# A graph network on one core: the gathers of a quad are issued only when the quad ahead has landed

### Which function is being tuned?

```python
src = jnp.concatenate([edge_index[0], loops])
dst = jnp.concatenate([edge_index[1], loops])        # 100000 edges sorted by dst, 6250 nodes
for l in range(L):                                   # L = 2
    xn = _layernorm(x, ln1_g[l], ln1_b[l])
    ...
    q = (xp @ Wq[l] + bq[l]).reshape(n, H, HD)       # H = 8 heads of HD = 16
    k = (xp @ Wk[l] + bk[l]).reshape(n, H, HD)
    v = (xp @ Wv[l] + bv[l]).reshape(n, H, HD)
    att = jnp.einsum('ehd,ehd->eh', q[dst], k[src]) / scale
    ...
    ex = jnp.exp(att - m[dst])
    s = jax.ops.segment_sum(ex, dst, num_segments=n)
    alpha = ex / (s[dst] + 1e-16)
    msg = (v[src] * alpha[:, :, None]).reshape(-1, D)
    aggr = jax.ops.segment_sum(msg, dst, num_segments=n)
    x = x + (aggr @ Wo[l] + bo[l])
    h = jax.nn.gelu(_layernorm(x, ln2_g[l], ln2_b[l]) @ W1[l] + b1[l], approximate=False)
    x = x + (h @ W2[l] + b2[l])
```

### What was edited?

Ahead of a quad's gathers, and behind the two waits that POOL has already, POOL also waits until all four gathers of the quad before have landed, by the semaphore of that quad's slots. The first quad of each layer has no such wait. Nothing else is changed.

```diff
                     if slot == 0:
                         pool.wait_ge(Z.idx, (k0 // QUADS + i) * HALVES + half + 1)
+                    if not (first and r == 0):
+                        before = i * HALVES + (r - 1) // KV_QUADS + 1
+                        pool.wait_ge(Z.kv_in[(r - 1) % KV_QUADS], 16 * QUAD * (k0 // KV_QUADS + before))
                     pool.sem_inc(Z.turn, 1)
                     for j in range(QUAD):
                         n = slot * QUAD + j
```

### What does the profiler show before the change?

The page is one execution under the profiler, slowest core; times in us unless marked ns, Lnnn a source line. Parts: engine busy times, 40 slices in busy tenths (PEclk is TensorE's granted clock), DMA queues, the critical chain, the costliest instruction groups (busy, mean ns, idle before and its releaser), DMA issues.

```text
span 2867.0 us, 60152 instructions
## 1 busy us (share of the span) xinstructions
PE 2233.0 (78%) x14170; PEld 1814.4 (63%) x14171; DVE 2048.6 (71%) x6533; ACT 1628.2 (57%) x4235; POOL 1777.4 (62%) x1900
## 2 busy tenths in 40 slices
PE   4999977766677887888788886667778877777777
PEld 3999933345566666666666654555666666666665
DVE  5777768856677778777877764667777677777773
ACT  3767535554455666666566634555556666565552
POOL 5010035557777777777777713777777777777771
PEclk9999978779989999999999977899999999999998
DMA  6767613333334344433333312333333333333331
GB/s 156 230 205 230 191 52 115 94 98 104 104 104 119 108 119 119 119 118 116 118 113 114 116 39 83 104 105 104 112 113 111 112 112 112 110 106 111 113 111 37
DMA packets 188105, 334.11 MB, mean 117 GB/s; under 512 B 39604, under 2 KB 98298, under 8 KB 187851
## 3 DMA queue, kind: packets, MB, share of 16 engines
q0 software_dynamic: 82704, 223.04, 26.7%
q1 hardware_dynamic: 105017, 108.23, 12.5%
q10 hardware_dynamic: 130, 0.40, 0.0%
HBM read 295.96 MB, written 20.72 MB: 110 GB/s over the span
## 4 chain that ended last, share of the span: by engine, by line
POOL 34%; PE 22%; issue 19%; DVE 17%; DVEq 2%; DMA 2%; ACT 1%; SPq 1%; POOLq 0%; ACTq 0%
POOL arena L1746 34%; PE bank L838 8%; DVE aggregate L1873 3%; PE bank L843 2%; DVE arena L1901 2%; PE bank L1485 2%; PE bank L1834 2%; PE bank L1488 1%; PE bank L1486 1%; PE bank L1495 1%; DVE bn L1233 1%; PE bank L1130 1%; DVEq L1862 1%; PE bank L1113 1%; DMA arena<-kv_rows,idx_stage 1%
## 5 line engine op out<-in xcount | busy, mean ns | idle before, releaser
L1746 POOL DMA_INDIRECT arena<-kv_rows,idx_stage x1664 | 1602.3, 963 | 611.9 <-issue 497.0
L1834 PE MATMUL bank<-arena 128*128 128x136 f32 x3328 | 605.4, 315 | 266.4 <-DVE aggregate L1873 264.4
L1834 PEld LDWEIGHTS bank<-arena 128*128 128x128 f32 x3328 | 474.6, 204 | 384.4 <-DVE aggregate L1873 273.2
L1873 DVE TENSOR_TENSOR aggregate<-bank,aggregate 128x136 f32 x1664 | 494.4, 297 | 200.5 <-DVE aggregate L1873 100.8
L1825 PE MATMUL bank<-queries,arena 128*128 x3328 | 493.0, 295 | 121.7 <-DVE arena L1901 120.0
L1825 PEld LDWEIGHTS bank<-queries,arena 128*128 128x128 f32 x3328 | 444.3, 208 | 151.5 <-issue 150.6
L1767 ACT ACTIVATE arena<-iota_n,at_negdst 128x128 f32<-128x128 f32 x1664 | 527.7, 391 | 13.2 <-issue 9.9
L1901 DVE TENSOR_TENSOR arena<-bank,arena 128x512 f32<-128x512 f32 x416 | 285.9, 687 | 255.8 <-DMA arena<-kv_rows,idx_stage 168.8
L1791 ACT ACTIVATE arena<-arena 128x32 f32<-128x32 f32 x416 | 94.2, 226 | 633.3 <-DVE arena L1923 632.9
L1810 PE MATMUL bank<-ident,arena 128*128 128x128 f32 x1664 | 276.9, 293 | 74.5 <-ACT arena L1772 67.5
L1913 DVE TENSOR_REDUCE arena<-arena 128x32 f32<-128x512 f32 x416 | 285.4, 686 | 59.6 <-DVE arena L1901 50.2
(11 more groups left out here) (268 smaller groups left out, 2663.0 us busy)
## 6 DMA issues: line engine op xcount, KB each, us to landing
arena<-in_edge_attr_dram SPq DMA_DIRECT2D x248, 256.0 KB, 3.0
arena<-kv_rows,idx_stage POOLq DMA_INDIRECT x1664
kv_rows<-arena SPq DMA_DIRECT2D x24, 512.0 KB, 3.9
x_stream<-arena SPq DMA_DIRECT2D x24, 256.0 KB, 2.6
queries<-arena SPq DMA_DIRECT2D x24, 256.0 KB, 2.7
arena<-in_x_dram SPq DMA_DIRECT2D x12, 256.0 KB, 4.1
arena<-aggregate SPq DMA_DIRECT2D x12, 256.0 KB, 4.4
x_rows<-arena SPq DMA_DIRECT2D x12, 256.0 KB, 3.6
```

The source lines that it names most:

```text
L1746: pool.indirect_dma_start(kv[:, n, :], None, kv_dram[l], bass.IndirectOffsetOnAxis(idx_stage[:, half % 2, n:n + 1], 0)).then_inc(Z.kv_in[s ...
L1834: pe.matmul(sums_of(j), sel[:, r % SEL_SLOTS, j, :], msg[:, r % 2, j, :], start=True, stop=True).then_inc(Z.sum, 1)
L1873: dve.tensor_tensor(a, sums_of(j), a, ALU.add).then_inc(Z.added, 1)
```

### How fast was the old version?

| | |
|---|---|
| median of three runs | 2869.64 us |
| the profiled execution | 2869.04 us, span 2867.0 us |
| busy, share of the span | PE 78%, DVE 71%, POOL 62%, ACT 57% |
| chain that ended last, by engine | POOL 34%, PE 22%, issue 19%, DVE 17% |
| gathers of line 1746, first and last start | 607.3 us and 2808.7 us |
| the first layer's last gather, the second layer's first | 1662.23 us and 1756.79 us |

### What did the forecast say?

The prediction took POOL's stream of gathers as the bound: 414 waits at 1.85 us each add 766 us, less 10 us at the layer ends, so 2870 + 766 - 10 = 3626 us, range 3550 to 3730.

### Faster or slower?

The edit cost 34.6% of the run time.

The change made the kernel slower: 3867.82 us (median of ten runs, 3863.59 to 3881.26) against 2872.79 us for the kernel before on the same chips. The ratio is 1.3463, with a 95% interval of 1.3435 to 1.3491. The direction was as forecast; the time lies above the range of 3550 to 3730 us.

What follows compares the result with a forecast made beforehand.

Steps and rivals of the forecast that it cites:

- the landing: From the end of a quad's fourth gather on POOL to DVE's start on its data: 1.90 us.
- POOL is the bound: In both attention layers POOL's 1,664 gathers, 947 ns each with 0.30 us between, set the pace.
- the ring: Rival: the ring of eight quads paces both layers, its slack takes the wait, time stays 2870 us; same 0.02.
- a chain that was gather and issue only: Second layer, 2400 to 2500 us: the chain of waits is all POOL, 75.7% gather and 23.9% issue.
- the absence of ring waits on POOL: POOL's waits for the ring of eight quads add up to only 9.4 us, 31 pieces of 0.3 us.
- the late landings: Mean of 0.05 us added for quads whose transfers meet the update's 256 and 512 KB moves.
- the restart: POOL's time to start its next gather after the landing: estimated 0.1 to 0.3 us, shown by no row.
- The layers' ends: At the two layer ends the updates lag less, giving back an estimated 10 us.

### Why the prediction had the direction right and the size too small

**The main cause.** POOL's stream of gathers set the pace of both attention layers, one gather every 1.25 us without a pause. With the change POOL stands still at every one of 414 quad boundaries for a whole round trip: the landing of the last gather, 1.80 us after that gather's shown end in the median, and then a restart of 0.79 us before the next gather begins. The gap grew from 0.30 us to 2.59 us in the median of all boundaries, and POOL's idle time inside the layers from 506.4 to 1499.3 us. That is 992.9 of the 1002.1 us by which the span grew, 967.9 us of it ahead of the gathers that wait.

Before the change this round trip was hidden, because POOL takes its instructions ahead of the gathers that it is running. In the trace of the kernel before, when POOL had passed the wait ahead of a quad, twelve gathers of the quads in front had still to start at 318 of 416 quads; with the change there were none at any. The runs show that this lead decides: with the same wait set on the quad two ahead, the waiting instruction was mostly held until the landing all the same, but with two issued gathers then still to start, and the kernel took 2879.32 us beside 2879.31 us without any such wait. With the wait behind the first gather of the next quad it took 3385.91 us, and behind the second, which gives the round trip 2.5 us of gathers to pass beside, 2894.09 us.

**Right: POOL is the bound, and the ring doesn't help.** The prediction read this from a chain that was gather and issue only, and from the absence of ring waits on POOL. With waits ahead of every second quad alone the kernel took 3382.84 us, half of the rise (503.5 us for 208 waits). A ring of eight quads smooths the consumers behind a steady producer, but the producer itself was the slow one.

**Right: the landing.** It was read from the idle DVE, which began 1.90 us after the end of a quad's fourth gather. After the change DVE starts 1.90 us after that end in the median, and the landings, where the trace holds them, come at 1.80 us, 0.1 us before DVE. The trace agrees with the Trainium skill, "Perfetto Trace Analysis", section "DMA Instruction — SWDGE (GPSIMD)": the end that the profile shows for such a transfer is the end of descriptor generation, not of the data. In this trace the data comes 1.8 us behind that end.

**Right in size, partly by luck: the late landings.** 0.05 us a quad were added for transfers that meet those of the update; the mean gap is 2.643 us and the median 2.592, so 0.05 us and 21 us in all. But of the 31 gaps that lie 0.2 us or more above the median, only 13, with some 7 us, have packets of the update's moves beside them in the trace; the other 18 have packets of the instruction queues, which the prediction didn't name. What delays a landing wasn't tried.

**Wrong: the restart, the term that was too small.** The prediction gave POOL 0.1 to 0.3 us to start again after the landing is seen, said that no row shows it, and came to a gap of 2.15 us and 766 us in all. Measured is 0.69 us from DVE's start to POOL's next gather, both released by one landing, and so a mean gap of 2.643 us: (2.643 - 2.15) x 414 = about 204 us of the 246 us missed between the two profiled executions. In the trace the interval from the end of the waiting instruction to the gather's start is 0.755 us at nearly every boundary. It is no price that every wait adds to the stream: the waits on the quad two ahead cost nothing, since POOL still had issued gathers to run while the next one was made ready. And a gather in front covers only its own 1.25 us of the round trip: with the wait behind the first gather the gap was 1.35 us in the median, which is 1.80 + 0.79 - 1.25 within 0.01 us, and not the 0.6 us that the rest of the landing alone would leave.

Rows of the kernel before did show the restart, where POOL had to start a gather after a real wait. In the chain of waits at the beginning of the first layer (start, duration, what), POOL's wait for the index copy of DVE is over at 606.50 us and the first gather starts at 607.33; at the beginning of the second layer the wait is over at 1756.03 us and the first gather starts at 1756.79:

```profile
606.50 0.84 issue
607.33 1.08 POOL arena L1746
608.72 0.95 POOL arena L1746
609.67 0.30 issue
...
1756.03 0.76 issue
1756.79 0.94 POOL arena L1746
```

The 0.84 and 0.76 us are the start of a gather from rest; the 0.30 us is the handover from one gather to the next. The prediction's 0.1 to 0.3 us have the size of the second, not of the first. With 1.90 us and 0.7 to 0.8 us the sum would have been (2.65 - 0.30) x 414 = 973 us, about 3840 us.

**Small terms.** The gathers were busy 10.4 us longer. The layers' ends were expected to give back 10 us; the start of the second layer gave back 11.5 us, but the end took 8.6 us more. Another 25 us are pauses that nobody forecast (below). Together these are some 44 us of the miss.

**TensorE's slower clock cost next to nothing here.** From 2400 to 2600 us PE was busy for 160.45 us at a granted clock of 0.96 of 2.4 GHz before, and for 133.77 us at 0.62 after; both are means over its two levels, 1.2 and 2.4 GHz, and PE stood idle between the quads for longer than before. POOL's own times add up to the span within 0.1 us. It may have a share in the 8.6 us by which the stretch behind the last gather grew, where PE was granted 0.81 before and 0.66 after; that wasn't tried.

### What carries over to other kernels?

When one engine issues transfers back to back and sets the pace, a wait for its own earlier transfer costs the part of the round trip (landing, then a start from rest) that later issues don't cover; two gathers of distance made the same wait almost free here, none made it cost 2.3 us each time. What counts is how much work the engine has issued ahead when the wait ends, not whether the data had landed when the wait began. Price such a wait from two rows: a consumer that sits idle for the data gives the landing, and the issuing engine's first instruction after a real wait gives the start from rest. The gap between back-to-back instructions says nothing of that start.

### What did the runs show of the hardware that was not expected?

POOL passes its waits up to twelve gathers, some 15 us, ahead of the gathers that it is running: in the trace of the kernel before the wait for fresh indices ahead of the ninth quad was over at 632.26 us, when the first gather of the sixth quad was about to start at 632.50.

A gather on POOL begins 0.755 us after the instruction that waited has ended, when POOL was at rest (414 boundaries of the kernel after, 0.754 to 0.772). Other work of POOL starts much faster: in the trace of the kernel before, a small tensor operation at 594.63 us began within 0.1 us of the DVE instruction that it waited for. So the time seems to belong to the start of the gather and not to the wake by the semaphore; which part of POOL takes it wasn't tried.

In the kernel after, 18 quads have a pause of 1.69 us behind their first gather, exactly 22 quads apart, as in this line of POOL's timeline:

```profile
2137.06 0.94 POOL L1749 DMA_INDIRECT arena<-kv_rows,idx_stage  x1 [2.65 <-issue]
2139.69 0.94 POOL L1749 DMA_INDIRECT arena<-kv_rows,idx_stage  x1 [1.69 <-issue]
2140.94 0.95 POOL L1749 DMA_INDIRECT arena<-kv_rows,idx_stage  x1 [0.30 <-issue]
```

They come to 18 x 1.4 = 25 us. With the wait behind the first gather the same 18 quads have a gap of 3.5 to 3.8 us ahead of their second gather in place of 1.35, which comes to some 39 us. The kernel before, the one that waits for the quad two ahead, and the one that waits ahead of every second quad have no such pause in these quads, and the one with the wait behind the second gather none over 0.71 us. So they show where POOL has little or nothing issued ahead; their cause stays open.
